# Rings of three banks without a joint, raw attention outputs in two buffers, and a later split of the maxima

**Trace summary.** The page is one execution under the profiler, slowest core; times in us unless marked ns, Lnnn a source line. Parts: engine busy times, 40 slices in busy tenths (PEclk is TensorE's granted clock), DMA queues, the critical chain, the costliest instruction groups (busy, mean ns, idle before and its releaser), DMA issues.

```text
span 444.0 us, 9764 instructions
## 1 busy us (share of the span) xinstructions
PE 418.8 (94%) x2640; PEld 183.3 (41%) x2640; DVE 357.6 (81%) x694; ACT 329.8 (74%) x646; POOL 184.2 (41%) x315
## 2 busy tenths in 40 slices
PE   6889998999999999999999999999999999988895
PEld 4754332343444343443444343443445343433332
DVE  6779998788887888888887888888887887989811
ACT  2124876688788888788788887788788887878783
POOL 3584353544524571535424471535434471330100
PEclk9999999899999999999999999999999999999999
DMA  7576341113512242213511242214421242221000
GB/s 192 127 211 195 113 166 38 53 63 139 176 51 66 106 144 98 83 63 146 167 61 59 100 148 94 83 63 152 161 72 49 99 159 83 83 66 53 1 27 24
DMA packets 32864, 44.78 MB, mean 101 GB/s; under 512 B 5763, under 2 KB 13315, under 8 KB 32845
## 3 DMA queue, kind: packets, MB, share of 16 engines
q1 hardware_dynamic: 31925, 43.43, 30.3%
q10 hardware_dynamic: 920, 1.12, 1.0%
HBM read 20.12 MB, written 23.04 MB: 97 GB/s over the span
## 4 chain that ended last, share of the span: by engine, by line
PE 84%; DVE 6%; SPq 2%; DMA 2%; issue 2%; ACT 2%; ACTq 0%; DVEq 0%
PE max_ps L607 31%; PE av_ps L643 29%; PE sh_ps L541 8%; PE sc_ps L631 5%; PE sh_ps L548 5%; DVE maxima L905 5%; PE sh_ps L536 2%; PE sh_ps L584 2%; SPq L330 2%; DMA K<-scratch 1%; ACT probs L739 1%; PE max_ps L631 1%; PE av_ps L664 1%; DMA rel_sb<-rel_in 1%; DMA scratch<-parts_k 1%
## 5 line engine op out<-in xcount | busy, mean ns | idle before, releaser
L905 DVE TENSOR_REDUCE maxima<-max_ps 128x1 f32<-128x512 f32 x512 | 321.3, 684 | 57.4 <-PE max_ps L607 56.3
L739 ACT ACTIVATE probs<-sc_ps 128x512 f32<-128x512 f32 x500 | 271.2, 605 | 61.9 <-PE sc_ps L631 59.2
L607 PE MATMUL max_ps<-K,Q 48*128 48x512 f32 x512 | 194.3, 449 | 8.8 <-DVE maxima L905 7.1
L631 PE MATMUL sc_ps<-Q,K 50*128 50x512 f32 x500 | 188.7, 452 | 0.0
L607 PEld LDWEIGHTS max_ps<-K,Q 48*128 48x128 f32 x512 | 85.2, 184 | 135.3 <-DVE maxima L905 114.8
L643 PE MATMUL av_ps<-probs,V 128*32 128x512 f32 x1024 | 137.2, 608 | 1.7 <-ACT probs L739 1.6
L631 PEld LDWEIGHTS sc_ps<-Q,K 50*128 50x128 f32 x500 | 82.6, 184 | 4.3 <-ACT probs L739 0.8
L1068 POOL TENSOR_TENSOR V<-v_stage,row_sb 128x32 f32<-128x32 f32 x128 | 27.8, 252 | 65.5 <-PE av_ps L643 50.2
L643 PEld LDWEIGHTS av_ps<-probs,V 128*32 128x32 f32 x1024 | 20.4, 108 | 35.3 <-ACT probs L739 27.4
L1018 POOL TENSOR_SCALAR res<-res_next 128x512 f32<-128x512 f32 x8 | 4.9, 618 | 51.5 <-issue 51.5
L750 ACT COPY o_raw<-av_ps 128x512 f32<-128x512 f32 x31 | 18.2, 587 | 8.4 <-PE av_ps L643 4.7
(11 more groups left out here) (99 smaller groups left out, 373.6 us busy)
## 6 DMA issues: line engine op xcount, KB each, us to landing
o_scratch<-o_raw SPq DMA_DIRECT2D x28, 256.0 KB, 2.1
Q<-scratch SPq DMA_DIRECT2D x64, 96.0 KB
K<-scratch SPq DMA_DIRECT2D x62, 96.0 KB
scratch<-parts_q SPq DMA_DIRECT2D x7, 512.0 KB, 2.7
scratch<-parts_k SPq DMA_DIRECT2D x7, 512.0 KB, 2.7
scratch<-parts_q SPq DMA_DIRECT2D x7, 256.0 KB, 2.9
scratch<-parts_k SPq DMA_DIRECT2D x7, 256.0 KB, 3.0
oC<-o_scratch SPq DMA_DIRECT2D x7, 256.0 KB, 3.6
```

The costliest lines, as they stand in the source:

```text
L607: nc.tensor.matmul(max_ps[:, bank(tile), :], Q[part, head // 2, i * P:(i + 1) * P], K[part, head // 2, :], start=True, stop=True).then_inc ...
L631: nc.tensor.matmul(score_ps(tile, b), K[part, head // 2, kt * P:(kt + 1) * P], Q[part, head // 2, :], start=True, stop=True).then_inc(scor ...
L739: nc.scalar.activation(probs[:, (4 * s + i) % RING, :], score_ps(4 * s + i, b), ACT.Exp, scale=SCALE).then_inc(probs_ready, 1)
L905: nc.vector.tensor_reduce(maxima[:, g % 2, 0, hg % 2, 0, col:col + 1].bitcast(fp32), max_ps[:, bank(tile), :], AX.X, ALU.max, negate=True) ...
```

**Old kernel.**

| what | value |
|---|---|
| time, median of 3 runs | 448.18 us (445.67 to 448.29) |
| the profiled execution's own time | 445.81 us |
| its span in the profile | 444.0 us |
| TensorE matmuls busy | 418.8 us (94%) |
| VectorE busy | 357.6 us (81%) |
| ScalarE busy | 329.8 us (74%) |
| GpSimd busy | 184.2 us (41%) |
| chain that ended last, by engine | TensorE 84%, VectorE 6%, others 2% or less each |

**Reference program.**

```python
def attn(x, ln_g, ln_b, w_qkv, b_qkv, w_rel, w_out, b_out):      # x: (8, 512, 128), 16 heads of 8
    xn = layernorm(x) * ln_g + ln_b
    q, k, v = split_heads(xn @ w_qkv + b_qkv)
    scores = einsum('bhqd,bhkd->bhqk', q, k) * 8 ** -0.5
    bias = (rel_pe @ w_rel)[i - j]                               # one value for each head and distance
    out = einsum('bhqk,bhkd->bhqd', softmax(scores + bias), v)
    return merge_heads(out) @ w_out + b_out

def ffn(x, W_r, W_k, W_v, mu_r, mu_k):
    xr, xk = (mu * x + (1 - mu) * previous_token(x) for mu in (mu_r, mu_k))
    return sigmoid(xr @ W_r.T) * (square(relu(xk @ W_k.T)) @ W_v.T)

xn = layernorm(x)
out = x + attn(xn, ...) + ffn(xn, ...)
```

**Change tried.** Before, `bank(tile)` went round three banks within a batch, and since a batch has 64 tiles, its last tile took bank 1 instead of bank 0. Now the ring goes on over the batches: `turn` shifts it by one bank a batch, so the loop's body holds three batches and is run twice, and every tile waits for the tile three before it. `o_raw` has two halves, one for even and one for odd groups, with a semaphore each for the stores, and the first group's store is issued earlier in SyncE's list. The two instructions that split a group's maxima follow the first reduce of the next group; only the last batch's last group is split at once.

```diff
-def bank(tile):
-    return 1 if tile == 4 * STEPS - 1 else tile % 3
...
+def turn_of(b):
+    return b * 4 * STEPS % 3
+
+def bank(tile, turn):
+    return (turn + tile) % 3

-DRAIN_BANKS = (1, 3, 2, 5, 0, 4)
+DRAIN_BANKS = (2, 5, 0, 3, 1, 4)

-        o_raw = sb("o_raw", [P, T])
+        o_raw = sb("o_raw", [P, 2, T])

         def bodies(eng, body):
-            body("first", 0)
-            with eng.Fori(1, B - 1) as b:
-                body("middle", b)
-            body("last", B - 1)
+            body("first", 0, turn_of(0))
+            with eng.Fori(1, B - 3, 3) as b:
+                for r in range(3):
+                    body("middle", b + r, turn_of(1 + r))
+            body("last", B - 1, turn_of(B - 1))

@@ write_o, load_sums (SyncE)
-                sp.dma_start(o_scratch[P * g:P * (g + 1)], o_raw[:, :]).then_inc(o_written, 16)
+                sp.dma_start(o_scratch[P * g:P * (g + 1)], o_raw[:, g % 2, :]).then_inc(o_written[g % 2], 16)
...
-                sp.wait_ge(o_written, 64 * (b + 1))
-                settle(sp)
+                for n in range(2):
+                    sp.wait_ge(o_written[n], 32 * (b + 1))
+                    settle(sp)

@@ body (SyncE)
                 if kind != "first":
                     load_o(b - 1)
+                write_o(0, b)
                 load_m(2, b)
                 for n in range(2):
                     sp.wait_ge(scratch_written[n], 32 * (b + 1))
                     settle(sp)
                 slab(0, b + 1)
-                write_o(0, b)
                 slab(1, b + 1)

@@ max_tile_of, score_tile_of (TensorE)
-                free = n - since_bank(tile) + 1
+                free = n - 2
...
-                        free = n - since_bank(tile) + 1
+                        free = n - 2

@@ read_av (ScalarE)
-                if isinstance(b, int) and b == B - 1 and s >= 4:
-                    act.wait_ge(o_made, s // 4)
-                elif positive(n):
-                    act.wait_ge(o_written, 16 * n)
-                nc.scalar.copy(o_raw[:, :], av_ps[:, :]).then_inc(o_raw_ready, 1)
+                if isinstance(b, int) and b == B - 1 and s >= 8:
+                    act.wait_ge(o_made, s // 4 - 1)
+                elif positive(n - 1):
+                    act.wait_ge(o_written[s // 4 % 2], 16 * (2 * b + s // 8))
+                nc.scalar.copy(o_raw[:, s // 4 % 2, :], av_ps[:, :]).then_inc(o_raw_ready, 1)

@@ reduce_tile, body (VectorE)
-                if pos % 4 == 3 and i == 3:
-                    split_maxima(g, b, n + 1)
+                if tile % 16 == 0 and positive(n):
+                    split_maxima((g - 1) % G, b if g > 0 else b - 1, n)
...
+                        if kind == "last" and ahead == 4 * STEPS - 1:
+                            split_maxima(G - 1, b, (b + 1) * 4 * STEPS)
```

**After the run.** Run time went up by 6.9%.

| | before | after |
|---|---|---|
| time, median | 446.93 us (443.84 to 448.29, 4 runs) | 478.03 us (474.07 to 479.56, 4 runs) |
| ratio, 95% interval | | 1.0689 (1.0633 to 1.0744) |
| profiled execution, its own time and span | 445.81 and 444.0 us | 479.56 and 477.8 us |
| granted TensorE clock, mean share of 2.4 GHz | 0.996 | 0.942 |
| TensorE matmuls busy | 418.8 us | 439.8 us |

The kernel became 7% slower. VectorE's work is unchanged, so the time came from waits and from the clock. Medians in this document are of all runs; the ratios leave out runs whose clock was disturbed, so the two can differ.

What follows compares the result with a forecast made beforehand. TensorE was taken to set the pace, 49.40 of 50.00 us in a middle batch. Gains of 4.5 to 5 us, less 1.5 to 2 us and 1.5 us for the later split, left about 1.5 us: 446.3 us, range 442.6 to 449.6.

Steps and rivals of the forecast that it cites:

- a change within 1%: Whole kernel: time within 1% of the kernel before, chance 0.68; faster by over 1% 0.19, slower by over 1% 0.13.
- The forecast's own sum: Whole kernel: 4.5 to 5 us gained, less 1.5 to 2 us (middle) and 1.5 us (ends), gives about 1.5 us.
- Both joints: Bank rings of maxima and scores: TensorE's waits of 0.28 and 0.16 us go, about 0.44 us a batch.
- the wait of the raw copy: ScalarE's 0.53 us wait for a store, once a batch, goes, and the next score matmul's 0.30 us lag with it.
- The raw outputs' part: Raw output stores: ending ScalarE's wait for a store returns 0.30 us a batch on TensorE; no cost was set against it.
- The later split costs about 0.2 us at three transposes of each middle batch: Middle batches: transposes wait about 0.2 us in three of four groups, partly given back; 1.5 to 2 us in all.
- 1.5 us at the ends: First and last batch: up to 0.5 us more wait for the split at each of some six transposes, taken as 1.5 us.
- The loop's branch shows no gap: Loop turn: no gap on TensorE at the branch, so fewer turns bring nothing.
- It ends slower if the transposes expose the whole wait for the split: Some 24 transposes each expose the whole 0.5 us: 12 us against 5 us gained, 455 us.

**Why the prediction was wrong.**

Forecast were 446.3 us, with a change within 1% as the likeliest outcome; measured were 478.03 us against 446.93 us, 7% slower. (The forecast's own sum, a gain of 1.5 us from the 448.18 us of the kernel before, makes 446.7 us; the slip is small beside the miss.)

**The main cause: a store that waits was moved ahead of a load that TensorE needs.** The change issues the store of a batch's first raw outputs earlier in SyncE's list, ahead of the load of the third group's maxima rows. The store has to wait until the load of the batch before has landed, and SyncE goes through its list in order, so the maxima rows, ready at 291.53 us in one batch, were sent for at 293.69 us; in the kernel before, they were sent for 0.10 us after they were ready. The score matmul waited for them in all six middle batches, 9.0 us in total. With the store put back alone the kernel took 450.85 us instead of 478.03 us. With the store early but three places in memory, so that it needs no wait, it took 453.36 us. The kernel before with the early store alone took 462.5 us instead of 448.05 us, with 8.4 us of the same wait.

**Most of the loss was not the waits but TensorE's clock, and the prediction had no term for it.** The profiled span grew by 477.8 - 444.0 = 33.8 us. New waits are 9.0 us for the maxima rows, 2.4 us at the loop's turn and 2.6 us at the transposes of the maxima (5.9 us, before 3.3 us), 14.0 us together. The clock took 27.7 - 1.8 = 25.9 us: the granted clock was about half, that is 1.2 GHz, for 57 us in four stretches, each behind a wait of 1.2 to 2.4 us: 25 us behind two waits for the maxima rows, 14 us behind a transpose that waited for the later split at the start, 18 us behind the loop's turn. The sum of 39.9 us is 6.1 us more than the growth; the gain in the six middle batches, 1.09 us each where it was measured by itself, makes 6.5 us and accounts for the rest. The four timed runs of the changed kernel had mean clocks of 0.942 to 0.955, so it was no accident of one run. The Trainium skill, "TensorE: Matmul & The Clock Gate", section "HAM oscillation — how this bites in real kernels", describes a matmul loop whose waits for DMA let the clock fall, so that the work behind each wait starts at half rate. The trace agrees in part: behind 2.06 us of wait for a DMA came 18 us at 0.53, which began about 2 us after the wait; but 2.12 us of the same wait were once followed by no fall.

Step by step, as the prediction had it:

- *Both joints and the wait of the raw copy go, 0.74 us a batch.* Right in mechanism, and the size was too small: with store, split and loop put back a middle batch took 48.65 us instead of 49.74 us, 1.09 us less, and the kernel 441.46 us (ratio 0.984, interval 0.973 to 0.995). That kernel is written out without a loop, but the gain is not from that: with the loop of three batches kept and only the store put back, the batches without the turn took 48.66 to 49.02 us.
- *The raw outputs' part was counted as gain alone.* This is the step that failed. It named the wait that the two buffers end, and put the earlier store at nothing without looking at what that store waits for itself or what stands behind it in SyncE's list. The runs showed 9.0 us of waits behind it, and 27.2 us between the change as made and the change with the store put back.
- *The later split costs about 0.2 us at three transposes of each middle batch, and 1.5 us at the ends.* Wrong place: with the later split alone the middle batches took 49.72 us, before 49.74 us, as the transpose had 0.37 us of slack behind the split and the later split left 0.05 us of it. At the ends its waits grew by 2.6 us. One of them, 1.17 us at 35 us of the span, was followed by 7 us at a clock of 0.56; the whole cost was about 4.5 us (451.71 us against 447.25 us).
- *The loop's branch shows no gap, so fewer turns bring nothing.* True of the short body, and the longer body was taken to be as free. With the three-batch body alone TensorE stood 2.90 us at the one turn and the kernel took 453.36 us instead of 448.05 us. The Trainium skill, "Runtime: NRT & Kernel Launch", section "Instruction fetch mechanics", says that a taken branch to a target outside what the sequencer holds has to wait for a fetch. The traces agree: 2.90 us at the turn of the long body, no gap at the turns of the short one, and none in the program written out without a loop. That the wait is one for instructions is inferred from this and from the instruction queues, which moved three packets in the 3.4 us around it and none in the kernel before between 140 and 392 us; no row names it.
- *It ends slower if the transposes expose the whole wait for the split, 455 us.* The direction was allowed for with the wrong mechanism: putting back the store, with the split left late, recovered 27.2 us of the 31.1 us.

What stays open: the parts do not add up. Taken by medians, what each part cost alone in the kernel before, early store (14.5 us), loop (5.3 us) and split (4.5 us), less the gain (5.8 us) makes 18.5 us, and the whole change cost 31.1 us. The clock is the likely difference, as it fell behind some of the waits and not behind others: in the changed kernel behind four of the twelve waits of over 1 us from 36 us of the span on. The wait at the loop's turn shows it too: 2.05 us with the store put back, then 0.74 and 0.92 in two stretches of 5 us; 2.07 us with three places in memory, then 8 us at 0.50. What decides it was not isolated.

**What to carry to other kernels.**

Before an entry of a DMA queue is moved forward, read what it waits for and who stands behind it: a wait in an in-order list is paid by everything after it, and the price is set by the most urgent of these. On a kernel bound by TensorE, count a new wait of 1 to 2 us not by its length alone but with the chance of a stretch at half clock behind it, and read the granted clock beside the busy share. When a loop body is made longer to remove one bubble a turn, look at the turn itself for a new one; here the body written out without a loop had neither.

**What the runs showed of the hardware that was not expected.**

- In the changed kernel, waits of 1.17 to 2.39 us were followed by 7 to 18 us at a granted clock of 0.51 to 0.53 of full speed, while TensorE was busy nearly all through the low stretch. Not every such wait did it: 2.12 us, which ended at 347.73 us of the span, left the clock at 1.00, and so did seven waits of 1.08 to 1.39 us.
- At a branch back over three batches of program TensorE stood for 2.05 to 2.90 us in four kernels (2.39 us in the changed one), while a branch back over one batch left no gap that the trace shows.
- The instruction queues moved no packet from 140 to 392 us of the kernel before, while its body of one batch was repeated, and 24 and 29 packets in all with the body of three batches against 9 and 10.
